# Selective-scan stage of a six-stage network: rows of C through DRAM instead of TensorE and ScalarE

## The chip, the cores and the metric

The kernel runs on one core of a Trainium2 chip. The metric is the time of one execution in device microseconds (us); the median of three runs is compared. The engines are TensorE (PE in the profile, with its weight loads as PEld), VectorE (DVE), ScalarE (ACT), GpSimd (POOL) and SyncE (SP, which here only issues DMAs).

## What is computed

Six stages work on a tensor x of 2 sequences of 1,024 tokens by 256 channels: a grouped feed-forward, attention, the grouped feed-forward again, a routed feed-forward, a Mamba layer, and the routed feed-forward again. Only the Mamba layer is touched. Its core, from the reference:

```python
def step(h, inp):
    d_t, B_t, C_t, x_t = inp
    dA = jnp.exp(d_t[..., None] * A)
    h = h * dA + d_t[..., None] * B_t[:, None, :] * x_t[..., None]
    y_t = jnp.sum(h * C_t[:, None, :], axis=-1)
    return (h, y_t)
```

There are 512 channels with 16 states each. B and C (16 rows each) come from a projection of x after its convolution; the step size delta is a softplus of another projection. The output is y plus a skip term, times silu(z), projected back to 256 channels and added to x.

## The kernel before

**Tiling.** The stage goes over four chunks (`CHS`) of 512 tokens, two per sequence. In a chunk, 64 products (`U`) are made in the order state by state: a step is one of 16 states, and each has four tiles g (128 channels by 512 tokens); j is the place in the chunk (0 to 63). So there are 64 steps and 256 tiles g.

**One step.** TensorE puts row n of B on all 128 partitions by a matmul with a picking matrix into the bank `bankBC` (`b_on_all`, L2237). VectorE multiplies it into delta times x for all four tiles at once (`state_inputs`, L2635). Then TensorE puts row n of C into the same bank (`c_on_all`, L2241), which has to wait for VectorE to be done with B, and ScalarE copies it out of the bank into one of two buffers `call` (`c_to_sbuf`, L2483), since GpSimd reads SBUF. Only after that copy may the next `b_on_all` overwrite the bank.

**One tile.** ScalarE makes the decay exp(delta A) into one of two PSUM banks (`decay`, L2476; it waits until the scan two tiles back has read the bank), VectorE runs the scan (`scan`, L2648) into one of six buffers `h` (HR), GpSimd multiplies by C into one of four buffers `hc` (HCR, L2184), and TensorE adds that up over the states in `bankY` with an identity matrix (`ysum`, L2257). In the first chunk of a sequence ScalarE also keeps the last column of every state (`keep_last`, L2468); the first scan of the second chunk waits for all of them.

**Order.** All of this is written out by hand as one queue per engine, each running strictly in order. ScalarE's loop over g does: decay(g+1), keep_last(g-1), at j%4 == 3 `c_to_sbuf` of the next step, then the jobs. TensorE's does: the B or C matmul, a job, `ysum(g-2)`. VectorE's does scan(g), and at j%4 == 2 `state_inputs` of the next step. The jobs prepare the next chunk while this one is scanned, by the place j: tables `PE_JOBS`, `ACT_JOBS`, `POOL_JOBS` and `DVE_JOBS`. On ScalarE these are: x at j = 2 to 11, convolution at 15 to 30, the silus at 31 (with three decays made ahead into SBUF, `decay_ahead`), the projection to B, C and the step size at 40 ("dbl"), softplus pieces at 42 to 56, z at 55 to 63. The last chunk has no jobs apart from the output products of the chunk before.

**Small tiles.** B and C leave their PSUM bank on ScalarE at j = 40 (`take_bc`) in a bf16 form for the picking matmuls and as float32 `raw_bc`, from which GpSimd takes the rest (`left_of_hi`). The tile `e` (`exp_minus_abs`) holds pieces of the softplus; `xpad` (`x_with_history`) holds x of the next chunk with three columns of history, read by the convolution.

## Time and profile before

| | |
|---|---|
| runs | 2423.44, 2427.85, 2431.72 us |
| median | 2427.85 us |
| the profiled execution's own time | 2422.2 us |
| its span in the profile | 2420.5 us |
| Mamba stage in it | about 1665 to 2240 us |
| loop over the 256 tiles | 1711.7 to 2233 us |
| TensorE's mean granted clock | 0.962 of 2.4 GHz |
| busy over the span | PE 90%, DVE 71%, ACT 48%, POOL 48% |

The stages follow each other behind a barrier, so the span is the sum of the stages, and inside a stage the engine that waits least sets the pace. A row of the timeline shows when an instruction started, how long it took and, in brackets, how long the engine had sat idle before it and who ended that. The windows view gives busy time per engine over a stretch: the stretch less the busy time is the idle time.

### The profile page before, as it was taken

Reading aid. Unit: us, or ns where it says so; the run is one execution under the profiler, and the core shown is the slowest. Engines: PE = TensorE matmul, PEld = TensorE weight load, DVE = VectorE, ACT = ScalarE, POOL = GpSimd, SP = SyncE. Lnnn points to the kernel's source line nnn. Section 1 sums busy time; section 2 is a strip of 40 time slices with the busy share of each in tenths; the row PEclk is TensorE's granted clock in tenths of the full one; section 3 lists DMA queues with packets and bytes.
Section 4 is the critical chain, followed back from the end, with each engine's and each line's share of the span. In section 5 each row is a group of like instructions: output and inputs, shape, how many; then the busy total and the mean of one; then the engine's idle time right before and its main releaser. Section 6 shows DMA issues by size and latency. Waiting matters only on the chain. (4 is left out here: it accounts for less than half of the span.)

```text
span 2420.5 us, 35676 instructions
## 1 busy us (share of the span) xinstructions
PE 2171.7 (90%) x11902; PEld 1649.6 (68%) x11932; DVE 1726.6 (71%) x3396; ACT 1156.7 (48%) x2272; POOL 1166.6 (48%) x1035
## 2 busy tenths in 40 slices
PE   6999889999999999999969998998888989877798
PEld 5778768888888888888857877785323334333587
DVE  6454467777776777677664544877898999898776
ACT  4333255555555555555443333423674656653431
POOL 2222365666565666566321222431476776776242
PEclk9999989999999999999989999998899999889899
DMA  3000100000000000000020000101000000000101
GB/s 109 1 1 1 50 13 1 4 12 10 1 14 2 10 1 1 2 1 1 1 75 1 1 1 16 33 7 30 1 1 0 0 1 0 1 0 0 35 21 35
DMA packets 26169, 30.04 MB, mean 12 GB/s; under 512 B 5745, under 2 KB 23409, under 8 KB 25986
## 3 DMA queue, kind: packets, MB, share of 16 engines
q1 hardware_dynamic: 25986, 27.73, 3.6%
q8 instruction: 98, 1.61, 0.3%
q14 instruction: 85, 0.70, 0.1%
HBM read 25.63 MB, written 2.10 MB: 11 GB/s over the span
## 5 line engine op out<-in xcount | busy, mean ns | idle before, releaser
L2184 POOL TENSOR_TENSOR mamba_state_times_C<-mamba_state,mamba_C_on_all 128x512 f32<-128x512 f32 x256 | 340.2, 1349 | 163.0 <-DVE mamba_state L2648 117.2
L1610 POOL TENSOR_SCALAR attn_prob<-attn_prob,attn_inv_row_sum,attn_step_gate 128x256 f32<-128x256 f32 (+7 forms) x256 | 210.6, 824 | 253.6 <-DVE attn_inv_row_sum L1932 251.3
L103 POOL TENSOR_TENSOR gffn_hiddenT_lo<-gffn_gate_up,gffn_hiddenT_hi 128x512 fp32r<-128x512 f32 x88 | 114.2, 1298 | 400.9 <-ACT gffn_hiddenT_hi L820 400.4
L1838 ACT CAST attn_probT_hi<-banks 128x512 fp32r<-128x512 f32 (+3 forms) x384 | 172.2, 484 | 236.0 <-PE banks L1727 236.0
L2257 PE MATMUL banks<-mamba_state_times_C,all_ident 128*128 128x512 f32 x512 | 273.9, 636 | 6.9 <-POOL mamba_state_times_C L2184 5.4
L103 DVE TENSOR_TENSOR attn_probT_lo<-banks,attn_probT_hi 128x512 fp32r<-128x512 f32 (+3 forms) x384 | 200.2, 549 | 58.9 <-ACT attn_probT_hi L1838 57.3
L1925 DVE TENSOR_REDUCE attn_row_max<-banks 128x1 f32<-128x256 f32 (+7 forms) x256 | 192.3, 751 | 65.9 <-PE banks L1718 63.1
L1830 ACT ACTIVATE attn_prob<-banks,attn_minus_max 128x256 f32<-128x256 f32 (+7 forms) x256 | 192.3, 751 | 39.0 <-DVE attn_minus_max L1927 38.4
L2476 ACT ACTIVATE banks<-mamba_delta,mamba_A 128x512 f32<-128x512 f32 x244 | 168.2, 691 | 66.5 <-DVE mamba_state L2648 64.8
L107 PE MATMUL banks<-attn_probT_hi,attn_v_hi 128*128 128x256 f32 (+1 forms) x640 | 184.5, 288 | 15.5 <-DVE attn_probT_lo L103 15.5
L1727 PE MATMUL banks<-all_ident,attn_prob 128*128 128x128 f32 x1152 | 173.5, 278 | 17.8 <-DVE attn_probT_lo L103 17.8
L2257 PEld LDWEIGHTS banks<-mamba_state_times_C,all_ident 128*128 128x128 f32 x512 | 98.3, 200 | 125.2 <-issue 70.0
L108 PE MATMUL banks<-attn_probT_lo,attn_v_hi 128*128 128x256 f32 (+1 forms) x640 | 180.8, 282 | 0.0
L109 PE MATMUL banks<-attn_probT_hi,attn_v_lo 128*128 128x256 f32 (+1 forms) x640 | 180.1, 281 | 0.0
L828 ACT ACTIVATE gffn_silu_gate<-banks 128x512 f32<-128x512 f32 x88 | 52.4, 597 | 255.6 <-PE banks L755 255.3
L2648 DVE TENSOR_TENSOR_SCAN mamba_state<-banks,mamba_last_state,mamba_state_input 128x512 f32<-128x512 f32 x122 | 148.8, 1270 | 14.8 <-ACT banks L2476 9.2
L2648 DVE TENSOR_TENSOR_SCAN mamba_state<-banks,mamba_state_input 128x512 f32<-128x512 f32 x122 | 143.1, 1211 | 22.3 <-ACT banks L2476 19.1
L1727 PEld LDWEIGHTS banks<-all_ident,attn_prob 128*128 128x128 f32 x1152 | 129.7, 143 | 33.5 <-issue 14.3
L904 DVE TENSOR_TENSOR gffn_gate_up<-gffn_silu_gate,banks 128x512 f32<-128x512 f32 x88 | 60.3, 685 | 124.5 <-ACT gffn_silu_gate L828 124.5
L2635 DVE TENSOR_TENSOR mamba_state_input<-mamba_delta_x,banks 128x2048 f32<-128x2048 f32 x64 | 145.0, 2265 | 2.3 <-PE banks L2237 2.2
L107 PEld LDWEIGHTS banks<-attn_probT_hi,attn_v_hi 128*128 128x128 f32 x640 | 122.5, 191 | 21.7 <-DVE attn_probT_lo L103 14.6
L108 PEld LDWEIGHTS banks<-attn_probT_lo,attn_v_hi 128*128 128x128 f32 x640 | 122.8, 192 | 0.0
(406 smaller groups left out, 6543.3 us busy)
## 6 DMA issues: line engine op xcount, KB each, us to landing
rffn_w<-in_f_w SPq DMA_DIRECT2D x16, 256.0 KB, 2.8
gffn_raw_w<-in_f_gate_proj_w SPq DMA_DIRECT2D x2, 1408.0 KB, 6.4
gffn_raw_w<-in_f_up_proj_w SPq DMA_DIRECT2D x2, 1408.0 KB, 9.4
gffn_raw_w<-in_f_down_proj_w SPq DMA_DIRECT2D x2, 1408.0 KB, 7.2
all_x<-in_x SPq DMA_DIRECT2D x4, 512.0 KB, 11.1
attn_wq<-in_at_wq SPq DMA_DIRECT2D x4, 512.0 KB, 3.9
attn_wo<-in_at_wo SPq DMA_DIRECT2D x4, 512.0 KB, 3.9
rffn_w<-in_f_w SPq DMA_DIRECT2D x16, 128.0 KB, 2.7
```

Source lines behind the costliest of these rows:

```text
L103: return eng.tensor_tensor(lo, value, hi.bitcast(F32), ALU.subtract)
L107: pe.matmul(out, lhs[0], rhs[0], start=start, stop=False)
L108: pe.matmul(out, lhs[0], rhs[1], start=False, stop=False)
L109: return pe.matmul(out, lhs[1], rhs[0], start=False, stop=stop)
L1610: pl.tensor_scalar(pr, pr, rden[:, n:n + 1], step_gate[:, b, i, h:h + 1], ALU.mult, ALU.mult).then_inc(s_sp, 1)
L1727: ins = pe.transpose(turn[part % 2][:, j * P:(j + 1) * P], prob[:, n % PB, (lo + j) * P:(lo + j + 1) * P], consts["ident"][:, :])
L1830: act.activation(prob[:, n % PB, 0:(i + 1) * P], score[n % 2][:, 0:(i + 1) * P], ACT.Exp, bias=ntop[:, n:n + 1], scale=SCALE, accum_out=de ...
L1838: act.copy(pT.hi[:, lo:lo + width, i % TB * P:(i % TB + 1) * P], turn[part % 2][:, 0:width * P].rearrange("p (j q) -> p j q", j=width)).th ...
L1925: dve.tensor_reduce(top[:, n:n + 1], score[n % 2][:, 0:(i + 1) * P], AX.X, ALU.max).then_inc(s_mx, 1)
L2184: pl.tensor_tensor(hc[:, g % HCR, :], h[:, g % HR, :], call[:, g // C % 2, :], ALU.mult).then_inc(s_hc, 1)
L2257: pe.matmul(bankY[c][:, :], consts["ident"][:, :], hc[:, g % HCR, :], start=False, stop=True, skip_group_check=True).then_inc(s_y, 1)
L2648: dve.tensor_tensor_scan(h[:, g % HR, :], decay_bank(g)[:, :], inp[:, step % 2, c, :], first, ALU.mult, ALU.add).then_inc(s_h, 1)
```

## The change

- C no longer goes through TensorE and ScalarE. `c_on_all`, `c_to_sbuf` and the waits on them are gone (64 matmuls, 64 copies).
- `raw_bc` has two buffers. SyncE's queue, after the eight weight loads, now has a loop over the 64 steps: at the first step of a chunk it stores the 16 rows of C (16 x 512 float32, 32 KB) to a DRAM tensor and waits for that; then for each step it loads one row of it onto all 128 partitions (256 KB written) into one of three buffers `call`, each with a semaphore of its own. The load of a step waits until GpSimd has finished with the step three before.
- GpSimd's product waits for that load's semaphore.
- On TensorE, `b_on_all(step+2)` stands where `c_on_all(step+1)` stood, and waits for `state_inputs(step+1)` alone.
- To make room in SBUF, `e` is no tile of its own but a view of `xpad` behind the history columns. This brings two waits on ScalarE (x of the next chunk waits for the last use of `e`; the first piece of the softplus waits for the history to be kept), and the first `keep_history` is issued earlier, ahead of the z copies.

```diff
-        e = pool.sb("exp_minus_abs", [P, C, BLK])
+        e = xpad[:, :, HIST:]
...
+                for step in range(CHS * S):
+                    ch, n = step // S, step % S
+                    if n == 0:
+                        sp.wait_ge(s_br, ch + 1)
+                        sp.dma_start(c_rows[ch * S:ch * S + S, :], raw_bc[S:2 * S, ch % 2, :]).then_inc(s_cr, 16)
+                        sp.wait_ge(s_cr, 16 * ch + 16)
+                    if step >= CB:
+                        sp.wait_ge(s_hc, (step - CB + 1) * C)
+                    sp.dma_start(call[:, step % CB, :],
+                                 c_rows[step:step + 1, :].broadcast_to([P, BLK])).then_inc(s_Cs[step % CB], 16)
...
-                    pl.wait_ge(s_Cs, g // C + 1)
+                    pl.wait_ge(s_Cs[g // C % CB], (g // C // CB + 1) * 16)
...
                     if step:
-                        pe.wait_ge(s_Cs, step)
+                        pe.wait_ge(s_db, step)
...
-                        if j == 0 and ch:
-                            c_on_all(step)
-                        if j == 1 and ch:
+                        if j == 1:
                             b_on_all(step + 1)
-                        if j % C == 0 and j:
-                            b_on_all(step + 1) if step % S < S - 1 or ch < CHS - 1 else None
-                        if j % C == C - 1 and j < U - 1:
-                            c_on_all(step + 1)
+                        if j % C == C - 1 and j < U - 1 and step + 2 < CHS * S:
+                            b_on_all(step + 2)
...
+                        if k:
+                            act.wait_ge(s_q, k * C)
...
+                    if c == 0 and k + 1 < CHS:
+                        act.wait_ge(s_hi, k + 2)
...
-                    if j == 0 and ch:
-                        c_to_sbuf(g // C)
...
-                    if j % C == C - 1 and j < U - 1:
-                        c_to_sbuf(g // C + 1)
```

ScalarE's queue before, tiles g = 3 to 8 of the first chunk (L2476 decay, L2468 the kept column, L2483 the copy of C, L2384 the x job):

```order
L2476 ACTIVATE banks<-mamba_delta,mamba_A 128x512
L2468 COPY mamba_last_state<-mamba_state 128x1
L2483 COPY mamba_C_on_all<-banks 128x512
L2476 ACTIVATE banks<-mamba_delta,mamba_A 128x512
L2468 COPY mamba_last_state<-mamba_state 128x1
L2476 ACTIVATE banks<-mamba_delta,mamba_A 128x512
L2468 COPY mamba_last_state<-mamba_state 128x1
L2384 COPY mamba_x_with_history<-banks 128x512
```

The same stretch after the change (L2485 decay, L2477 the kept column, L2389 the x job):

```order
L2485 ACTIVATE banks<-mamba_delta,mamba_A 128x512
L2477 COPY mamba_last_state<-mamba_state 128x1
L2485 ACTIVATE banks<-mamba_delta,mamba_A 128x512
L2477 COPY mamba_last_state<-mamba_state 128x1
L2485 ACTIVATE banks<-mamba_delta,mamba_A 128x512
L2477 COPY mamba_last_state<-mamba_state 128x1
L2389 COPY mamba_x_with_history<-banks 128x512
```

The copy between two decays is gone, and with it the only wait there for TensorE; the rest keeps its order.

TensorE's queue before, from the x job at j = 6 (L2202) to j = 9 (L2257 is `ysum`, L2241 C, L2237 B):

```order
L2202 MATMUL banks<-mamba_xT,mamba_in_proj_w 128x512 x2
L2257 MATMUL banks<-mamba_state_times_C,all_ident 128x512
L2241 MATMUL banks<-mamba_BC_parts,mamba_row_pick 128x512
L2257 MATMUL banks<-mamba_state_times_C,all_ident 128x512
L2237 MATMUL banks<-mamba_BC_parts,mamba_row_pick 128x512
L2257 MATMUL banks<-mamba_state_times_C,all_ident 128x512
L2202 MATMUL banks<-mamba_xT,mamba_in_proj_w 128x512 x2
```

And after (L2216 the x job, L2266 `ysum`, L2251 B):

```order
L2216 MATMUL banks<-mamba_xT,mamba_in_proj_w 128x512 x2
L2266 MATMUL banks<-mamba_state_times_C,all_ident 128x512
L2251 MATMUL banks<-mamba_BC_parts,mamba_row_pick 128x512
L2266 MATMUL banks<-mamba_state_times_C,all_ident 128x512 x2
L2216 MATMUL banks<-mamba_xT,mamba_in_proj_w 128x512 x2
```

The B matmul of the step after next stands one tile earlier, in the place of C.

## Rows read from the trace of the kernel before

**Rows 1.** Windows: us; busy (count) PE, PEld, DVE, ACT, POOL; clock; DMA; the chunks.

```profile
1711.70:1843.00 131.30, 111.51 (x244) 42.21 (x244) 119.87 (x88) 85.29 (x188) 94.67 (x70) 0.93 0.00 0
1843.00:1975.00 132.00, 117.04 (x265) 47.58 (x266) 116.89 (x88) 73.92 (x113) 88.70 (x67) 0.91 0.00 0
1975.00:2108.00 133.00, 120.36 (x289) 50.43 (x288) 121.90 (x95) 83.50 (x179) 95.42 (x72) 0.96 0.00 1
2108.00:2232.00 124.00, 93.23 (x212) 35.41 (x211) 120.93 (x93) 58.29 (x86) 85.55 (x67) 0.93 0.00 0
```

**Rows 2.** Waits in the loop, 1711.7 to 2233: total us, times, longest.

```profile
ACT mamba_C_on_all L2483 <- PE banks L2241: 137.3, 61, 7.3
DVE mamba_state L2648 <- ACT banks L2476: 28.2, 26, 3.0
```

**Rows 3.** Timeline around a stall of the first chunk, x jobs.

```profile
1731.08 0.58 ACT L2483 COPY mamba_C_on_all<-banks 128x512 f32<-128x512 f32 x1 [5.36 <-PE banks L2241]
1731.56 0.70 ACT L2476 ACTIVATE banks<-mamba_delta,mamba_A 128x512 f32<-128x512 f32 x1
1732.29 2.41 DVE L2648 TENSOR_TENSOR_SCAN mamba_state<-banks,mamba_state_input 128x512 f32<-128x512 f32 x2 [2.90 <-ACT banks L2476]
```

**Rows 4.** Timeline where the second chunk starts.

```profile
1843.19 0.39 PE L2241 MATMUL banks<-mamba_BC_parts,mamba_row_pick 96*128 96x512 bf16 x1 [2.25 <-DVE mamba_state_input L2635]
1843.62 0.58 ACT L2483 COPY mamba_C_on_all<-banks 128x512 f32<-128x512 f32 x1 [3.53 <-PE banks L2241]
1844.73 0.18 ACT L2468 COPY mamba_last_state<-mamba_state 128x1 f32<-128x1 f32 x1
1845.00 1.28 DVE L2648 TENSOR_TENSOR_SCAN mamba_state<-banks,mamba_last_state,mamba_state_input 128x512 f32<-128x512 f32 x1 [1.86 <-issue]
```

**Rows 5.** Timeline, VectorE: one stall of each further kind.

```profile
1860.13 2.29 DVE L2635 TENSOR_TENSOR mamba_state_input<-mamba_delta_x,banks 128x2048 f32<-128x2048 f32 x1 [2.21 <-PE banks L2237]
1947.01 1.28 DVE L2648 TENSOR_TENSOR_SCAN mamba_state<-banks,mamba_last_state,mamba_state_input 128x512 f32<-128x512 f32 x1 [3.03 <-ACT banks L2476]
1782.99 3.47 DVE L2648 TENSOR_TENSOR_SCAN mamba_state<-banks,mamba_state_input 128x512 f32<-128x512 f32 x3 [1.82 <-issue]
```

**Rows 6.** Groups of instructions in the loop: count, then busy us and mean ns.

```profile
L2483 ACT COPY mamba_C_on_all<-banks 128x512 f32<-128x512 f32 x64 | 37.4, 585 | 137.3 <-PE banks L2241 137.3
L2184 POOL TENSOR_TENSOR mamba_state_times_C<-mamba_state,mamba_C_on_all 128x512 f32<-128x512 f32 x256 | 340.2, 1349 | 163.0 <-DVE mamba_state L2648 117.2 <-PE banks L2257 23.1 <-ACT mamba_C_on_all L2483 21.4
L2384 ACT COPY mamba_x_with_history<-banks 128x512 f32<-128x512 f32 x12 | 7.0, 585 | 2.3 <-PE banks L2202 2.3
L2635 DVE TENSOR_TENSOR mamba_state_input<-mamba_delta_x,banks 128x2048 f32<-128x2048 f32 x64 | 145.0, 2265 | 2.3 <-PE banks L2237 2.2
L2648 DVE TENSOR_TENSOR_SCAN mamba_state<-banks,mamba_last_state,mamba_state_input 128x512 f32<-128x512 f32 x122 | 148.8, 1270 | 14.8 <-ACT banks L2476 9.2 <-issue 5.6
L2648 DVE TENSOR_TENSOR_SCAN mamba_state<-banks,mamba_state_input 128x512 f32<-128x512 f32 x122 | 143.1, 1211 | 22.3 <-ACT banks L2476 19.1 <-issue 3.1
```

**Rows 7.** The page's DMA issues: KB each, median us to landing.

```profile
rffn_w<-in_f_w SPq DMA_DIRECT2D x16, 256.0 KB, 2.8
gffn_raw_w<-in_f_gate_proj_w SPq DMA_DIRECT2D x2, 1408.0 KB, 6.4
```

**Rows 8.** Timeline before the loop: VectorE's statistics, during and after weight loads; first kept history.

```profile
1665.77 1.05 DVE L2578 BATCH_NORM_STATS2 mamba_bn_stats<-all_x 128x6 f32<-128x256 f32 x3
1671.86 2.70 DVE L2670 BATCH_NORM_STATS2 mamba_bn_stats<-all_x 128x6 f32<-128x256 f32 x8
1707.48 0.21 ACT L2401 COPY mamba_x_with_history<-mamba_x_with_history 128x12 f32<-128x12 f32 x1
```

**Rows 9.** Windows view, shorter stretches (columns as in Rows 1).

```profile
1843.00:1880.00 37.00, 31.96 (x71) 13.30 (x72) 30.14 (x25) 14.98 (x25) 18.83 (x15) 0.91 0.00 1
1975.00:2012.00 37.00, 33.63 (x81) 13.90 (x80) 34.29 (x29) 18.88 (x43) 23.37 (x19) 1.00 0.00 1
2145.00:2170.00 25.00, 19.20 (x38) 6.69 (x37) 25.00 (x20) 12.76 (x20) 18.65 (x16) 0.86 0.00 0
```

More of the change, by code:

```diff
@@ L2423, in take_bc @@
                     act.copy(bc3[0:2 * S, k % 2, :], bank[0:2 * S, :]).then_inc(s_bh, 1)
-                    act.copy(raw_bc[:, :], bank[0:2 * S, :]).then_inc(s_br, 1)
+                    if k >= 2:
+                        act.wait_ge(s_hc, (k - 1) * U)
+                    act.copy(raw_bc[:, k % 2, :], bank[0:2 * S, :]).then_inc(s_br, 1)
                 def take_mid(k):
@@ L2477, in decay @@
                                    scale=a[:, j % C, j // C:j // C + 1]).then_inc(s_dA, 1)
-                def c_to_sbuf(step):
-                    act.wait_ge(s_C, step + 1)
-                    if step >= 2:
-                        act.wait_ge(s_hc, (step - 1) * C)
-                    act.copy(call[:, step % 2, :], bankBC[:, :]).then_inc(s_Cs, 1)
                 act.wait_ge(s_var, 1)
```

25 lines of the change are left out of this document (11 added, 14 removed).

## The prediction

> **What bounds the kernel now.** I first looked for the loop in the timeline, then cut it into its four chunks with the windows view, then read the waits, and last the timeline around each idle stretch of the engine that waits least. In every chunk that engine is VectorE: 119.87 busy of 131.30 us, 116.89 of 132.00, 121.90 of 133.00, 120.93 of 124.00 [rows 1]. That is 479.6 us busy in the 520.3 us of the four windows, or 521.3 us from the first input product to the last gate, so VectorE has 41.7 us of idle time; nothing that leaves VectorE's own instructions alone can bring more. The change alters none of them in number. TensorE looks nearly as busy, but its matmuls overlap, and it waits for VectorE often. GpSimd mostly waits for scans: 117.2 us [rows 6]. So the question is which of VectorE's 41.7 us hang on C.
>
> The waits show the link. ScalarE waited 137.3 us, 61 times and up to 7.3 us at once, for the C matmul [rows 2]. Most of that costs nothing; what costs is the decay queued behind the copy. VectorE waited 28.2 us for decays [rows 2] and 5.6 + 3.1 = 8.7 us for "issue", both in front of scans [rows 6]. The stall at 1732.29 shows how [rows 3]: TensorE is still working through x products and sums when C is wanted; ScalarE's copy starts at 1731.08, after 5.36 us of waiting for it; the decay at 1731.56; the scan at 1732.29, after 2.90 us idle. The decay needed nothing of C: it needed an earlier scan, long over.
>
> **The change part by part.** VectorE's timeline has 35 idle stretches of 0.29 us and more in the loop, 40.0 us in all. I sorted them by what ends them.
>
> 1. x jobs: three stalls as in [rows 3], 2.90, 2.79 and 2.67 us, one per chunk with jobs. Without the copy ScalarE goes straight to the decay, and its x job behind that was ready. All 8.4 us go. Next in line would be GpSimd (six buffers of state and four of products lie between VectorE and the sums), which stood waiting for C itself there.
> 2. Start of a sequence's second chunk: twice 1.86 us, booked as "issue". ScalarE's queue has the copy of C first, then a decay, then the last kept column, which the first scan needs [rows 4]. The copy waits for the input product (2.27 us, [rows 6]) and the C matmul; the decay behind it (0.70 us as in [rows 3]) and the kept column (0.18) then fit beside the input product. 3.7 us go, and 0.66 us at the very first step for the same reason: 4.4 us.
> 3. A late B: 2.21 us once [rows 5]. B's matmul moves a tile earlier and loses the wait for ScalarE. 2.2 us go.
> 4. Convolution jobs: stalls of 0.98, 0.98, 0.67 and 0.63 us, of the pattern of [rows 3] with a convolution job between the copy and the decay. The first three stand behind a copy of C and go, 2.6 us; the last stands behind the building of diagonals and stays.
> 5. Softplus jobs, j = 40 to 58: 18 stalls, 15.9 us, the longest of 3.03 us [rows 5]. Here ScalarE also has one to three instructions of a job between two decays. At j = 43, 47 and 51 the job follows the copy; without it, the job starts while VectorE is in its input product and is covered. At j = 40 three copies from PSUM (3 x 0.585 = 1.8 us by the copies in [rows 6]) stand before a decay whatever happens to C, and I leave about 0.8 us per chunk; near 1947 TensorE is late as well, and I leave 1.5 us. Bounds: none to all of the 15.9; taken 12.0, since 14 of the 18 have the copy ahead of them.
> 6. Silu jobs: 1.82 [rows 5], 1.30 and 0.69 us, where ScalarE runs two silus and two table loads. They stay, as do 1.19 us in which GpSimd held the state buffers, and 0.9 us at the end for the last sums.
>
> Gone: 8.4 + 4.4 + 2.2 + 2.6 + 12.0 = 29.6 us. Left: about 12 us.
>
> **What is added.** (a) 64 loads of 256 KB. A weight load of that size lands in 2.8 us [rows 7]. A load is issued when GpSimd ends the step three before, and is wanted two whole steps later: VectorE's own work in a step is 2.27 + 4 x 1.21 = 7.1 us [rows 6], so the lead is at least 14.2 us, five times the landing. At a chunk's start the store (32 KB) and its wait stand ahead of the loads in SyncE's queue. They are reached at j = 52, when the rows have been in SBUF since j = 40; the first load of the chunk is free to go at j = 56 and wanted at j = 64. With 2.8 us for each of store and load that is 6 us against two steps and more. What is queued behind them on SyncE is only further loads. No row shows this traffic beside the scan. The nearest are VectorE's statistics [rows 8]: 0.35 us each while 1 MB of weights was landing, 0.34 after. That is 4% at most, and loads would be in flight for 2.8 of some 7.7 us of a step, so the bounds are 0 and 0.04 x 0.36 x 480 = 7 us; taken 0, since a group of three holds more of its last instruction's tail than one of eight. (b) `e` inside `xpad`. ScalarE writes 128x512 of `xpad` in 585 ns and of the unpadded `call` in 585 ns [rows 6], so the wider row pitch costs nothing on it, and I take the same for VectorE and GpSimd. The new waits: x at j = 2 needs GpSimd's job of j = 58 before, and softplus at j = 42 needs history kept at j = 30 or 32; that is eight and ten tiles' distance, and GpSimd trails by one to two. Cost 0. Before the loop the history copy of 0.21 us [rows 8] stands ahead of the step sizes' chain instead of beside it: +0.2 us. (c) TensorE loses 64 matmuls, ScalarE 37.4 us of copies [rows 6]; neither is the bound, so this is worth only what is counted above.
>
> **A second-order loss.** With VectorE's pauses gone, TensorE and GpSimd lose time to catch up. The stall of 1.19 us already is of that kind. I give back 2.4 us (two more such). Sum: 29.6 - 2.4 - 0.2 = **27 us**. Against the profiled execution: span 2420.5 - 27 = 2393.5, its own time 2422.2 - 27 = 2395. The median of the runs lies 5.7 us above that execution, so 2427.85 - 27 = **2401 us**, 1.1% less. The 0.3% that a measurement of this kernel can tell from no change is 7.3 us, so "faster" needs a time below 2420.6.
>
> **Rivals.**
>
> *The next wait takes over.* GpSimd's product waits for TensorE's sums (23.1 us, [rows 6]) and the scan for a state buffer. If that chain is what limits the x and softplus stretches once C is gone, items 1, 3 and 5 yield a third of their 22.6 us instead of 20: 7.5 + 4.4 + 2.6 = 14.5 us, time 2413. For it: TensorE was 117 of 132 us busy in the second chunk, at clock 0.91. Against: the chain has ten buffers of slack, TensorE gets less to do, and its worst lateness was in front of C.
>
> *TensorE's clock falls; slower.* In the same jobs, 37 us long, VectorE idled 6.86 us in a chunk at clock 0.91 and 2.71 us at 1.00 [rows 9]. Clock 0.91 means 18% of the stretch, 6.7 us, at 1.2 GHz instead of 2.4, so a microsecond at the low clock cost 4.15/6.7 = 0.62 us in such a stretch. To eat the 27 us and 7.3 more, 55 us more of it would be needed; the loop's mean clock is 0.93 [rows 1], which is 14% or 73 us at the low level. So the rival decides from a mean clock of about 0.88 down; at 0.85 it is 156 us, 83 more, +52 - 27 = +25 us, 2453. For it: TensorE waits for the input products (2.25 us in [rows 4]) with fewer matmuls between the waits. Against: at 0.86 in the last chunk, without jobs, VectorE was busy 25.00 of 25.00 us [rows 9], and an engine that falls behind has no pauses that would lower its clock. The Trainium skill (TensorE: Matmul & The Clock Gate, Part 1) says that the clock falls to 1.2 GHz when TensorE has been idle and rises with sustained work; by that rule, taking 64 matmuls away speaks for this rival, and its time would be the 2453 just worked out.
>
> *C comes too late; slower.* If the row is read by one of the 16 DMA engines instead of all, its rate is bounded by [rows 7]: 1408 KB in 6.4 us on 16 is 13.8 KB/us on one, 18.6 us for a load. That is above the 14.2 us of lead and above a step, and the loop would take 64 x 18.6 = 1190 us, some 670 more, 3100 in all. The point from which it decides is a landing of about 14 us. Against: the destination has 128 partitions as the weight loads have. The Trainium skill (DMA: Bandwidth & Descriptors, "Why a DMA increments its semaphore by 16 and not by 1") says that the number of engines is the largest up to 16 that divides the slowest dimension of both sides; a broadcast row has 128 there, so by that page all 16 work and the forecast stands.
>
> *C was never in the way.* If the decays are held by the jobs, whose bank TensorE fills, ScalarE waits for those in place of C, and only items 2 and 3 come: 6.6 us, 2421, within 0.3%. Against: in [rows 3] the decay behind the copy started with the copy's end, with no job between them.
>
> **How the numbers follow.** Forecast (gain 20 to 38 us) 0.72; next wait takes over (8 to 20 us) 0.13; never in the way 0.07; clock 0.05; late C 0.03. The high end of the gain is all but the silus' 3.8 us: 38 us, 2390. The low end reaches into the second case, to 2418, which leaves out 0.15 to 0.2. Faster by over 0.3%: 0.72 + 0.13 = 0.85, plus 0.01; within: 0.06; slower: 0.08.
>
> **What would show it.** In the profile after: VectorE busy about 480 us in a loop of 492 to 497 us; its wait for decays down from 28.2 to 5 us or less; the chunk-start stalls of 1.86 us gone; silu stalls of 1 to 2 us still there; ScalarE's waits in the loop now for scans; 64 loads landing in 3 to 5 us; no wait of GpSimd for a DMA but perhaps the first. The prediction is wrong if VectorE's own busy time grows by more than 5 us, if GpSimd waits for DMAs, if waits for a late `ysum` or state buffer exceed 10 us, or if the loop's clock is under 0.88.

## The result, and the profile after

| | before | changed kernel |
|---|---|---|
| median of 4 runs each, same chip | 2428.07 us | 2395.24 us |
| lowest to highest | 2423.44 to 2431.72 | 2391.90 to 2401.37 |
| ratio to before, 95% interval | | 0.9869 [0.9841, 0.9896] |
| profiled execution: its time, its span | 2422.2, 2420.5 us | 2391.9, 2390.2 us |
| loop, first input product to last gate | 519.99 us | 492.35 us |

The change saves 1.3%. The forecast was 2401 us, 1.1% less, with a range of 2390 to 2418. Of the 30.3 us by which the span is shorter, 27.6 lie in the loop. The other 2.7 lie outside it: the first input product starts at 1708.9 instead of 1711.7, and 2.9 us were there already when this stage began (1662.01 against 1664.92), from stages that the change doesn't touch. The median came 5.8 us below the forecast: 0.6 us of that from the loop, 2.7 from outside it, and 2.5 because the profiled execution now lies 3.3 us below its median and not 5.9. So the loop is what the forecast is judged by.

Windows view of the changed kernel: the loop, then its four chunks (columns as in [rows 1]).

```profile
1708.90:2201.30 492.40, 420.48 (x942) 172.37 (x941) 481.47 (x361) 268.56 (x501) 360.48 (x274) 0.94 0.10 33
1708.90:1830.00 121.10, 104.19 (x224) 40.28 (x224) 117.30 (x87) 76.56 (x170) 91.79 (x69) 0.94 0.11 33
1830.00:1950.00 120.00, 107.94 (x251) 45.45 (x250) 116.94 (x87) 65.40 (x96) 86.79 (x67) 0.94 0.11 34
1950.00:2074.00 124.00, 113.41 (x264) 48.24 (x263) 120.79 (x92) 74.54 (x158) 93.07 (x70) 0.95 0.10 35
2074.00:2202.00 128.00, 95.63 (x209) 39.05 (x210) 126.43 (x98) 52.06 (x77) 88.83 (x70) 0.92 0.09 31
```

The same view of the kernel before, the loop in one window.

```profile
1711.70:2231.70 520.00, 441.87 (x1007) 175.36 (x1007) 479.59 (x361) 301.01 (x566) 364.35 (x274) 0.93 0.00 0
```

VectorE is busy for 481.5 of 492.4 us, where it was 479.6 of 520.0. So its idle time went from 40.4 to 10.9 us, 29.5 less, and its own work grew by 1.9 us: 29.5 - 1.9 = 27.6. The clock (the last column but two) is 0.94, against 0.93. DMA moves 33 GB/s where there was nothing.

Waits in the loop of the changed kernel (total us, times, longest).

```profile
ACT banks L2485 <- DVE mamba_state L2646: 187.4, 163, 4.7
POOL mamba_state_times_C L2198 <- DVE mamba_state L2646: 104.1, 62, 13.2
PE banks L2251 <- DVE mamba_state_input L2633: 57.1, 33, 4.4
POOL mamba_state_times_C L2198 <- PE banks L2266: 34.3, 37, 3.2
DVE mamba_state L2646 <- ACT banks L2485: 9.6, 10, 2.0
ACT mamba_x_with_history L2389 <- PE banks L2216: 8.9, 8, 2.1
```

ScalarE's 137.3 us of waiting for C [rows 2] is gone; ScalarE now waits mostly for scans: it is ahead of VectorE and held by the decay's bank. The scan's wait for decays fell from 28.2 us [rows 2] to 9.6. GpSimd waits 34.3 us for TensorE's sums, where it waited 23.1 [rows 6]: that side became later, not earlier. TensorE's 57.1 us of waiting for the input product are not new either. The kernel before had such a wait at the same place in the queue, for the matmul of C:

```profile
PE banks L2241 <- DVE mamba_state_input L2635: 62.8, 41, 4.3
```

Groups of VectorE's instructions in that loop (count, busy us and mean ns, idle before).

```profile
L2646 DVE TENSOR_TENSOR_SCAN mamba_state<-banks,mamba_last_state,mamba_state_input 128x512 f32<-128x512 f32 x122 | 148.0, 1261 | 2.9 <-ACT banks L2485 2.6
L2646 DVE TENSOR_TENSOR_SCAN mamba_state<-banks,mamba_state_input 128x512 f32<-128x512 f32 x122 | 141.3, 1202 | 7.0 <-ACT banks L2485 6.9
L2611 DVE TENSOR_TENSOR mamba_delta_x<-mamba_delta,mamba_x_conv 128x1024 f32<-128x1024 f32 x6 | 10.7, 1781 | 0.0
```

The scans are no slower for the loads: 1261 and 1202 ns against 1270 and 1211 [rows 6]. What grew most is the product of step size and x, from 7.2 to 10.7 us for six; the same group in the kernel before:

```profile
L2613 DVE TENSOR_TENSOR mamba_delta_x<-mamba_delta,mamba_x_conv 128x1024 f32<-128x1024 f32 x6 | 7.2, 1194 | 0.0
```

The page's DMA issues (KB each, median us to landing).

```profile
mamba_C_on_all<-mamba_C_rows SPq DMA_DIRECT2D x64, 256.0 KB, 3.1
```

**Stall by stall.** I listed VectorE's idle stretches of 0.25 us and more in both loops and sorted them as the prediction did. The last column is a second profile of the same changed kernel (the run `again` below).

| item of the prediction | idle before | idle after | gone | forecast gone | idle in again |
|---|---|---|---|---|---|
| 1 x jobs (j = 12) | 8.4 | 3.6 | 4.8 | 8.4 | 7.6 |
| 2 start of a second chunk, first step | 4.4 | 0 | 4.4 | 4.4 | 0 |
| 3 late B | 2.2 | 0 | 2.2 | 2.2 | 0 |
| 4 convolution jobs | 3.3 | 0.4 | 2.9 | 2.6 | 0.4 |
| 5 softplus jobs | 15.9 | 5.6 | 10.4 | 12.0 | 4.6 |
| 6 silu jobs | 3.8 | 0 | 3.8 | 0 | 0 |
| state buffers held | 1.2 | 0 | 1.2 | 0 | 0 |
| last sums | 0.9 | 0.3 | 0.6 | 0 | 0.4 |

The total that was forecast (29.6 us gone, 2.4 given back) and the total that came (29.5 less idle, 1.9 more busy) agree; items 1 and 6 do not, and they missed in opposite directions. Of item 1 the first profile is the milder one: stalls of 1.63 and 1.96 us and none in the second chunk, against 3.01, 2.60 and 1.96 us in again, where only 0.8 of the 8.4 us are gone. One of the stalls that stayed, in the timeline of the changed kernel:

```profile
1727.28 0.59 ACT L2389 COPY mamba_x_with_history<-banks 128x512 f32<-128x512 f32 x1 [1.81 <-PE banks L2216]
1727.76 0.70 ACT L2485 ACTIVATE banks<-mamba_delta,mamba_A 128x512 f32<-128x512 f32 x1
1728.49 1.22 DVE L2646 TENSOR_TENSOR_SCAN mamba_state<-banks,mamba_state_input 128x512 f32<-128x512 f32 x1 [1.63 <-ACT banks L2485]
```

It has the form of [rows 3], with ScalarE's own x job in the place of the copy of C: the job waits 1.81 us for TensorE's x product, and the decay queues behind it. In [rows 3] that job stood behind the copy and found its product ready (it starts at 1732.27, without idle time); without the copy ScalarE reaches it earlier. So the copy was not the only thing there that waited for TensorE: the x job does too. TensorE's timeline in the same place shows why the x products come late:

```profile
1716.90 0.61 PE L2251 MATMUL banks<-mamba_BC_parts,mamba_row_pick 96*128 96x512 bf16 x1 [1.88 <-DVE mamba_state_input L2633]
1717.30 3.08 PE L2216 MATMUL banks<-mamba_xT,mamba_in_proj_w 128*128 128x512 f32 x4
1725.37 1.88 PE L2216 MATMUL banks<-mamba_xT,mamba_in_proj_w 128*128 128x512 f32 x4
```

B's matmul waits for an input product, and the x products are queued behind it. The four after the wait take 3.08 us, at a granted clock of 0.59 from 1717.30 to 1720.20, and four later ones 1.88, at 1.00.

The silu stall [rows 5, the third row] is gone. Timeline of the changed kernel in the same place:

```profile
1767.04 1.28 ACT L2411 ACT_TABLE_LOAD   x1
1773.48 1.28 DVE L2646 TENSOR_TENSOR_SCAN mamba_state<-mamba_decay_ahead,mamba_state_input 128x512 f32<-128x512 f32 x1
1774.68 3.42 DVE L2646 TENSOR_TENSOR_SCAN mamba_state<-banks,mamba_state_input 128x512 f32<-128x512 f32 x3
```

The table load ahead of the silus starts at 1767.04, 3.62 us after the input product of its step (1763.42). In the kernel before it started at 1775.62, 5.85 us after the same product (1769.77), since the copy of C of j = 31, with 1.42 us of waiting for the matmul, stood ahead of it in ScalarE's queue. The 2.23 us between the two are more than the stall of 1.82. Below, e4_order and e2_copy bear this out.

The start of the second chunk has no stall left. VectorE goes from the input product straight into the scan, where it had idled 1.86 us [rows 4]:

```profile
1830.24 2.25 DVE L2633 TENSOR_TENSOR mamba_state_input<-mamba_delta_x,banks 128x2048 f32<-128x2048 f32 x1
1832.54 1.28 DVE L2646 TENSOR_TENSOR_SCAN mamba_state<-banks,mamba_last_state,mamba_state_input 128x512 f32<-128x512 f32 x1
```

### The profile page after: what moved, and what is told of

Same layout as the page of the kernel before. It is cut to its first block and busy times, and to the rows that moved or that the text cites. A ratio compares the mean times of both kernels' runs of the same rounds, so it can differ in the third digit from the quotient of the medians.

```text
span 2390.2 us, 35525 instructions
## 1 busy us (share of the span) xinstructions
PE 2150.7 (90%) x11868; PEld 1643.6 (69%) x11868; DVE 1727.9 (72%) x3396; ACT 1124.4 (47%) x2208; POOL 1162.1 (49%) x1035
## 3 DMA queue, kind: packets, MB, share of 16 engines
HBM read 42.41 MB, written 2.23 MB: 19 GB/s over the span
## 5 line engine op out<-in xcount | busy, mean ns | idle before, releaser
L2266 PE MATMUL banks<-mamba_state_times_C,all_ident 128*128 128x512 f32 x512 | 263.2, 629 | 11.7 <-POOL mamba_state_times_C L2198 10.7
L2485 ACT ACTIVATE banks<-mamba_delta,mamba_A 128x512 f32<-128x512 f32 x244 | 168.1, 690 | 188.5 <-DVE mamba_state L2646 187.4
L1925 DVE TENSOR_REDUCE attn_row_max<-banks 128x1 f32<-128x256 f32 (+7 forms) x256 | 192.0, 750 | 65.7 <-PE banks L1718 62.8
L107 PE MATMUL banks<-attn_probT_hi,attn_v_hi 128*128 128x256 f32 (+1 forms) x640 | 184.6, 288 | 15.5 <-DVE attn_probT_lo L103 15.5
L2266 PEld LDWEIGHTS banks<-mamba_state_times_C,all_ident 128*128 128x128 f32 x512 | 97.9, 199 | 145.0 <-issue 91.3
L2646 DVE TENSOR_TENSOR_SCAN mamba_state<-banks,mamba_last_state,mamba_state_input 128x512 f32<-128x512 f32 x122 | 148.0, 1261 | 2.9 <-ACT banks L2485 2.6
L2646 DVE TENSOR_TENSOR_SCAN mamba_state<-banks,mamba_state_input 128x512 f32<-128x512 f32 x122 | 141.3, 1202 | 7.0 <-ACT banks L2485 6.9
```

What stands on the lines that cost most here:

```text
L107: pe.matmul(out, lhs[0], rhs[0], start=start, stop=False)
L1925: dve.tensor_reduce(top[:, n:n + 1], score[n % 2][:, 0:(i + 1) * P], AX.X, ALU.max).then_inc(s_mx, 1)
L2266: pe.matmul(bankY[c][:, :], consts["ident"][:, :], hc[:, g % HCR, :], start=False, stop=True, skip_group_check=True).then_inc(s_y, 1)
L2646: dve.tensor_tensor_scan(h[:, g % HR, :], decay_bank(g)[:, :], inp[:, step % 2, c, :], first, ALU.mult, ALU.add).then_inc(s_h, 1)
```

## The experiments

The theory: the gain comes from ScalarE's wait for the C matmul, with decays queued behind it; not from the copy's own 0.585 us, nor from the 64 matmuls, nor from the loads, which cost nothing. Rivals: it is ScalarE's busy time; it is TensorE's work; the loads cost something that a larger gain hides; B's earlier place does part of it. Each kernel was profiled once. In these profiles the first statistics of the Mamba stage start anywhere from 1662 to 1673 us, by what the stages before it took, so the loops are compared first and the medians beside them. "Loop" is from the first input product to the last gate of the profiled execution, "idle" is loop less VectorE's busy time, the clock is the loop's.

| kernel | median us | ratio [95%] | loop | idle | clock |
|---|---|---|---|---|---|
| before | 2428.07 | 1 | 520.0 | 40.4 | 0.93 |
| the change | 2395.24 | 0.9869 [0.9841, 0.9896] | 492.4 | 10.9 | 0.94 |
| again: the change, unaltered | 2399.06 | 0.9888 [0.9855, 0.992] | 495.0 | 13.7 | 0.94 |
| e1_wait: ScalarE waits, copies nothing | 2414.32 | 0.9973 [0.9949, 0.9997] | 510.5 | 28.9 | 0.93 |
| e2_copy: ScalarE copies, waits for nothing | 2405.22 | 0.9911 [0.9883, 0.9939] | 495.4 | 14.1 | 0.93 |
| e3_bplace: B a tile later, as before | 2390.62 | 0.985 [0.9817, 0.9884] | 486.2 | 5.9 | 0.98 |
| e11_blater: B two tiles later | 2393.34 | 0.9854 [0.9822, 0.9886] | 487.6 | 7.1 | 0.97 |
| e12_pewait: as e3, but TensorE waits where the change has B | 2395.39 | 0.9871 [0.984, 0.9902] | 492.4 | 10.5 | 0.94 |
| e5_pe: B's matmul twice | 2394.86 | 0.9873 [0.9847, 0.99] | 495.7 | 14.1 | 0.94 |
| e9_dma: every load twice | 2396.08 | 0.9872 [0.9848, 0.9895] | 494.3 | 13.1 | 0.93 |
| e7_cb2: two C buffers, not three | 2398.47 | 0.9891 [0.9858, 0.9924] | 495.3 | 14.0 | 0.94 |
| e6_cb1: one C buffer | 2471.83 | 1.0192 [1.0165, 1.0218] | 566.0 | 76.4 | 0.91 |
| e4_order: before, copy of C later in ScalarE's queue | 2410.98 | 0.9943 [0.9924, 0.9962] | 504.8 | 24.1 | 0.95 |
| e10_tile: before, with `e` inside `xpad` | 2428.54 | 1.0024 [1.0005, 1.0043] | 525.5 | 43.6 | 0.92 |

Each ratio is against runs of the kernel before that shared the call (medians 2422.04 for again, e1, e2, e3; 2423.64 for e4 to e7; 2422.17 for e9 to e12).

**again.** The changed kernel unaltered, as the base that the edits are read against.

> The changed kernel unaltered, as the measure for the runs beside it on the same chip. Expected 0.987 of the kernel before.

The loop took 494.97 us here and 492.35 in the first profile. So two executions of one kernel differ by 2.6 us in the loop, and a difference of that size, up to about 3 us, is read as none.

**e1_wait and e2_copy: the wait without the copy, the copy without the wait.** Both put something into ScalarE's queue at the places of the old copy. e1 brings the wait back, against B's matmul, which in this kernel stands where the matmul of C waited:

```
@@ e1_wait
-                        if j == 1:
+                        if j == (0 if ch else 1):
...
+                    if j == 0 and ch:
+                        act.wait_ge(s_B, g // C + 2)
...
+                    if j % C == C - 1 and j < U - 1 and g // C + 2 < CHS * S:
+                        act.wait_ge(s_B, g // C + 3)
@@ e2_copy
...
+                    if j % C == C - 1 and j < U - 1:
+                        if g // C:
+                            act.wait_ge(s_spent, g // C)
+                        act.copy(spent[:, :], win[:, 0, 0:BLK]).then_inc(s_spent, 1)
```

> The changed kernel, in which ScalarE again waits at the 63 places of the old copy of C for the matmul that TensorE makes there (now B's), but copies nothing; at a chunk's start B's matmul stands one tile earlier so that the wait has the old object. If the cost was the wait in ScalarE's queue ahead of the decays (my theory), 18 to 25 us of the 28 us gained are lost again: about 0.995 to 0.998 of the kernel before, with stalls of VectorE for decays near 25 us and those of 1.86 us at two chunk starts back. If it was ScalarE's 37 us of copying, or TensorE's 64 matmuls, nothing is lost: 0.987.

> The changed kernel, in which ScalarE makes a copy of 128x512 float32 at the same 63 places, from a weight tile to a spare one, so that it has the old work and waits for nobody. If the wait was the cost, only the places where ScalarE is also busy with jobs lose something: 0 to 6 us, ratio 0.987 to 0.990. If the work was the cost, it loses 20 us or more: 0.995 or above.

Windows view and waits of e1_wait, the loop:

```profile
1709.40:2219.90 510.50, 427.21 (x943) 172.54 (x941) 481.54 (x361) 269.06 (x501) 360.61 (x274) 0.93 0.10 32
...
ACT banks L2485 <- PE banks L2251: 39.0, 11, 7.0
DVE mamba_state L2650 <- ACT banks L2485: 22.9, 13, 4.9
DVE mamba_state L2650 <- issue: 4.5, 4, 1.4
```

Windows view of e2_copy, the loop:

```profile
1718.30:2213.70 495.40, 421.98 (x943) 172.24 (x941) 481.34 (x361) 301.61 (x564) 360.95 (x274) 0.93 0.11 33
```

e1 loses 15.5 us of loop against again, 18.1 against the first profile, out of the 27.6 that the change won, with ScalarE as little busy as in the changed kernel (269 us). e2 has all of ScalarE's old busy time (302 us) and loses 0.4 us of loop, which is none. So of the two it is the wait. But 15.5 us is less than the 18 to 25 expected, and e1's loop is still 9.5 us shorter than that of the kernel before. No run has the copy behind the wait, with the next B matmul waiting for the copy as it did before, so what part of the 9.5 us hangs on that stays open. e2's ratio, 0.9911, lies just above the 0.987 to 0.990 expected, and its median is 6 us above again's; in its profile these 6 us lie ahead of the stage (first statistics at 1671.9 against 1665.7), and the loop is as long. In e1 the stalls at the x jobs grow from 3.01, 2.60 and 1.96 us in again to 4.92, 3.30 and 3.66, and those of [rows 4] come back, 1.38 us each. Timeline where its second chunk starts:

```profile
1837.13 2.26 DVE L2637 TENSOR_TENSOR mamba_state_input<-mamba_delta_x,banks 128x2048 f32<-128x2048 f32 x1
1839.44 0.39 PE L2251 MATMUL banks<-mamba_BC_parts,mamba_row_pick 96*128 96x512 bf16 x1 [0.73 <-DVE mamba_state_input L2637]
1839.87 0.69 ACT L2485 ACTIVATE banks<-mamba_delta,mamba_A 128x512 f32<-128x512 f32 x1 [2.26 <-PE banks L2251]
1840.49 0.18 ACT L2477 COPY mamba_last_state<-mamba_state 128x1 f32<-128x1 f32 x1
1840.76 1.28 DVE L2650 TENSOR_TENSOR_SCAN mamba_state<-banks,mamba_last_state,mamba_state_input 128x512 f32<-128x512 f32 x1 [1.38 <-issue]
```

Without the copy the same chain costs 1.38 us of VectorE's time instead of 1.86. The 0.48 us between them is about the copy's length (0.585), so here the copy seems to count, in a chain that VectorE waits for.

**e4_order: can the gain be had without DRAM?** The kernel before, with the copy of C moved one tile later in ScalarE's queue (diff against the kernel before):

```
-                    if j == 0 and ch:
-                        c_to_sbuf(g // C)
...
-                    if j % C == C - 1 and j < U - 1:
+                    if j == SILU_AT:
...
+                    elif j % C == 0 and g and j != SILU_AT + 1:
+                        c_to_sbuf(g // C)
```

> The kernel before, with ScalarE's copy of C one tile later in its queue: behind the next decay and kept column instead of ahead of them (except ahead of the silus, where it stays). C still goes over TensorE and ScalarE. If the wait ahead of the decay was the cost, moving it brings a good part of the gain without any DMA: 12 to 22 us, 0.991 to 0.995 of the kernel before. If C's way over TensorE itself, or the load on it, was the cost, about 1.000.

Windows view and waits of e4_order, the loop:

```profile
1709.40:2214.20 504.80, 431.30 (x1007) 174.95 (x1007) 480.69 (x361) 298.99 (x566) 366.93 (x274) 0.95 0.00 1
...
ACT mamba_C_on_all L2483 <- PE banks L2241: 23.2, 20, 2.2
DVE mamba_state L2648 <- ACT banks L2476: 18.0, 15, 2.0
```

ScalarE's wait for C fell from 137.3 us [rows 2] to 23.2, the longest from 7.3 to 2.2, with every instruction still there. The loop is 15.2 us shorter, 55% of the change's 27.6, and the whole kernel 0.57% faster, where the change brings 1.1 to 1.3%. So about half of what DRAM buys was a matter of where the wait stood. Ahead of the silus this edit leaves the copy where it was, and there the three silu stalls are still 1.83, 0.70 and 1.31 us. e2, with a copy there that waits for nothing, has none of them, and e1, with a wait and no copy, has 1.14 and 0.63 us. So C's wait made them.

**e3_bplace, e11_blater, e12_pewait: the place of B's matmul.** The change also moves B's matmul from the first tile of a step to the last tile of the step before. e3 puts it back, e11 puts it one tile later still, and e12 has e3's place with a wait of TensorE, which issues nothing, at the change's place:

```
@@ e3_bplace
+                b_on_all(1)
...
-                        if j == 1:
+                        if j == 1 and ch:
+                            b_on_all(step + 1)
+                        if j % C == 0 and j and step + 1 < CHS * S:
                             b_on_all(step + 1)
-                        if j % C == C - 1 and j < U - 1 and step + 2 < CHS * S:
-                            b_on_all(step + 2)
@@ e12_pewait, on top of that
+                        if j % C == C - 1 and j < U - 1:
+                            pe.wait_ge(s_db, step + 2)
@@ e11_blater, in place of that
+                        if j % C == 1 and g > 1 and step + 1 < CHS * S:
...
```

> The changed kernel with B's matmul back at its old place, one tile later, and without its old wait for ScalarE. My item 3 says 2 us: 0.987 to 0.989. If the earlier B is what freed VectorE, 8 us or more are lost, 0.990 or above, with VectorE waiting for B.

> The changed kernel with B's matmul two tiles later than there, one later than in e3_bplace: at the second tile of the step before the one that needs it. TensorE then hardly waits for the input product: clock 0.97 to 1.0 and a loop of 483 to 487 us, 0.983 to 0.986, if TensorE is never more than two tiles late. If it is, VectorE waits for B in each such step: over 490 us.

> The kernel of e3_bplace (B's matmul one tile later) with one wait more on TensorE: at the place where B's matmul stands in the changed kernel it waits for the input product as that matmul does, but issues nothing there. Work and order are those of e3_bplace, whose loop took 486 us at a mean granted clock of 0.98, against 492 to 495 us at 0.94 in the changed kernel. If what B's place costs is TensorE's wait for VectorE (TensorE idles there, its clock falls, and x products and sums come late), this gives the changed kernel's loop again: 491 to 496 us, clock 0.93 to 0.95, ratio 0.987 to 0.989. If it is the place of the matmul itself, the loop stays at 486 us: 0.985.

Windows view and waits of e3_bplace, the loop:

```profile
1718.90:2205.00 486.10, 414.32 (x943) 162.19 (x943) 480.24 (x361) 268.16 (x501) 363.87 (x274) 0.98 0.11 34
...
PE banks L2251 <- DVE mamba_state_input L2634: 19.1, 21, 3.0
POOL mamba_state_times_C L2198 <- PE banks L2266: 8.5, 10, 1.3
DVE mamba_state L2647 <- ACT banks L2486: 4.7, 7, 1.4
```

The same of e12_pewait:

```profile
1711.90:2204.30 492.40, 418.92 (x943) 171.36 (x943) 481.87 (x361) 268.52 (x501) 361.44 (x274) 0.94 0.11 33
...
PE banks L2266 <- DVE mamba_state_input L2636: 29.8, 14, 3.1
PE banks L2216 <- DVE mamba_state_input L2636: 15.3, 5, 3.4
POOL mamba_state_times_C L2198 <- PE banks L2266: 32.2, 32, 3.2
```

With B back in its place TensorE waits 19.1 us for the input product instead of 57.1, GpSimd 8.5 us for TensorE instead of 34.3, the scans 4.7 us for decays instead of 9.6, and the clock is 0.98 instead of 0.94. Of the stalls at the x jobs one of 0.43 us is left. Neither value that was expected came (0.987 to 0.989, or 0.990 and more): the kernel got faster. Seven kernels wait at the change's place (the change, again, e2, e5, e7, e9, e12): their loops are 492.4 to 495.7 us, clock 0.93 or 0.94. Two don't (e3, e11): 486.2 and 487.6 us, clock 0.98 and 0.97. In whole times the intervals of e3 and of the change overlap; beside again, on the same chip in the same call, e3's median is 0.35% lower. e12 tells what about the place costs: the matmul itself stands where e3 has it, only the wait is at the change's place, and the loop, the clock and the waits are back (492.4 us, 0.94, 32.2 us of GpSimd for TensorE). In whole times e12 and e3 are not told apart (2395.39 and 2390.62 us, intervals that overlap); this rests on the loops of nine profiles. TensorE runs its queue in order. At that wait it has sums and x products queued behind, whose inputs are ready; it idles, the loop's granted clock is 0.94 instead of 0.98, and the work behind comes late. How much of the 6 us is the clock and how much the lateness, the runs don't separate.

e3 has the lowest median of all kernels run and is faster than the kernel before by 1.5%; e11 is about its equal: VectorE waits for a late B twice there (1.15 and 1.31 us), and the loop is 1.4 us longer, within what two executions differ by.

**e5_pe: TensorE's work.** B's matmul is issued twice, so TensorE has its 64 short matmuls back, at no new wait.

```
+                    pe.matmul(bankBC[:, :], pick[:, n:n + 1].broadcast_to([6 * S, P]), bc3[:, ch % 2, :], start=True, stop=True)
```

> The changed kernel with every B matmul made twice, so that TensorE has the 64 matmuls back, at the place of the old C matmul, and nobody waits for them but through its queue. If TensorE's load is no part of the gain: 0 to 3 us, 0.987 to 0.988. If TensorE's lateness carried the gain: 8 us or more, 0.990 or above.

Loop 495.7 us beside 495.0 of again, TensorE 431 us busy instead of 420. That 64 matmuls fewer run on TensorE is worth nothing measurable here.

**e6_cb1 and e7_cb2: the lead of the loads.** `CB = 3` becomes 1 and 2.

```
@@ e6_cb1
-        CB = 3
+        CB = 1
@@ e7_cb2
-        CB = 3
+        CB = 2
```

> The changed kernel with one buffer of C instead of three: a load is issued when GpSimd is done with the step before, so that its landing (3.1 us median in the profile) is fully exposed to GpSimd. The pace is then GpSimd's four products (4 x 1.3 us) and the landing with its issue, about 8.6 to 9.0 us a step: 64 x 8.8 = 563 us of loop against 492, 70 us more, 1.014 to 1.020. If GpSimd's buffers absorbed it, nothing.

> The changed kernel with two buffers of C: one step of lead, 7.1 us and more, against a landing of 3.1 us. Expected no loss, 0.987. If landings are often late (over 7 us), GpSimd waits for DMA and 5 us or more are lost.

With two buffers nothing changes: loop 495.3 us, no wait for a DMA. With one, the load is issued when GpSimd ends a step and wanted by the next product. Waits of e6_cb1, the loop:

```profile
POOL mamba_state_times_C L2198 <- DMA mamba_C_on_all<-mamba_C_rows: 162.6, 51, 4.2
```

That is 3.2 us a time, the landing of 3.1. GpSimd waited 162.6 us and the loop lost 71.0 against again. The rest came out of GpSimd's other waits: for scans 47.6 us instead of 105.6, for TensorE's sums 0.4 instead of 34.3. This is the price of no lead, and it would have made the kernel 1.9% slower than before.

**e9_dma: the price of the traffic.** Each load of C is issued twice, the second into a spent buffer.

```
+                    if step:
+                        sp.wait_ge(s_spent, 16 * step)
+                    sp.dma_start(spent[:, :], c_rows[step:step + 1, :].broadcast_to([P, BLK])).then_inc(s_spent, 16)
```

> The changed kernel with every load of a row of C made twice, the second into a spare buffer: 256 KB more per step, 66 GB/s in the loop instead of 33. I took 0 us for what the loads cost the engines, with a bound of 7 us. If 0: VectorE's scans keep their mean of 1.20 and 1.26 us and the ratio stays at 0.987 to 0.989. If the loads slow SBUF accesses by a per cent each, scans are 1% longer and 5 to 7 us are lost.

Windows view by its numbers: 65 GB/s and a DMA share of 0.25 in the loop, where the change has 33 and 0.10. The page's DMA issues and the groups of e9_dma:

```profile
mamba_C_on_all<-mamba_C_rows SPq DMA_DIRECT2D x64, 256.0 KB, 3.6
mamba_spent<-mamba_C_rows SPq DMA_DIRECT2D x64, 256.0 KB, 4.3
...
L2652 DVE TENSOR_TENSOR_SCAN mamba_state<-banks,mamba_last_state,mamba_state_input 128x512 f32<-128x512 f32 x122 | 148.0, 1261 | 3.3 <-ACT banks L2491 2.9 <-DVE mamba_state_input L2639 0.2
L2652 DVE TENSOR_TENSOR_SCAN mamba_state<-banks,mamba_state_input 128x512 f32<-128x512 f32 x122 | 141.3, 1202 | 8.9 <-ACT banks L2491 8.8
```

Twice the traffic, the same scans to the nanosecond, the same loop as again (494.3 us), the same ratio as the change. What one load costs beside the scan doesn't show.

**e10_tile: `e` inside `xpad`, alone.** The kernel before with only this part of the change (diff against the kernel before):

```
-        e = pool.sb("exp_minus_abs", [P, C, BLK])
+        e = xpad[:, :, HIST:]
...
+                        if k:
+                            act.wait_ge(s_q, k * C)
...
+                    if c == 0 and k + 1 < CHS:
+                        act.wait_ge(s_hi, k + 2)
...
+                keep_history(0)
...
-                keep_history(0)
```

> The kernel before with one part of the change alone: the tile of the softplus pieces lies in the padded tile of x, with its two new waits on ScalarE and the earlier first history copy. C goes the old way. I took 0.2 us: 1.000, within 0.998 to 1.002. If pitch or waits cost something, VectorE's idle time grows over 40.4 us and the ratio is above 1.002.

Windows view of e10_tile, the loop:

```profile
1711.80:2237.30 525.50, 445.70 (x1007) 178.81 (x1007) 481.86 (x361) 300.64 (x565) 362.59 (x274) 0.92 0.00 0
```

The ratio is 1.0024, just over the 1.002 that was expected at most, and its interval begins at 1.0005. The loop is 5.5 us longer: 2.3 us of VectorE's busy time, of the size of the 1.9 us that the changed kernel has more, and 3.2 us of idle time. The part before the loop is 0.1 us longer, where 0.2 was forecast. So the shared tile costs about a quarter of a per cent in the kernel before. The idle time is not the two new waits: in this loop ScalarE waits for TensorE and for scans, and for nothing else. It may be the difference of one execution.

The busy time can be followed. The product of step size and x takes 1685 ns in the mean, and one at a time it is either 1.19 us or more than 2. Timeline of one, before and in the changed kernel, with GpSimd's product beside it:

```profile
1828.04 1.19 DVE L2613 TENSOR_TENSOR mamba_delta_x<-mamba_delta,mamba_x_conv 128x1024 f32<-128x1024 f32 x1
1828.07 3.52 POOL L2184 TENSOR_TENSOR mamba_state_times_C<-mamba_state,mamba_C_on_all 128x512 f32<-128x512 f32 x2
...
1816.22 3.46 POOL L2198 TENSOR_TENSOR mamba_state_times_C<-mamba_state,mamba_C_on_all 128x512 f32<-128x512 f32 x2
1816.36 2.20 DVE L2611 TENSOR_TENSOR mamba_delta_x<-mamba_delta,mamba_x_conv 128x1024 f32<-128x1024 f32 x1
```

Where GpSimd's product starts 0.14 us ahead, VectorE's takes 2.20 us; where VectorE starts 0.03 us ahead, it takes 1.19. With `e` in `xpad`, GpSimd's job in front (the product that reads `e`) takes 2.08 us instead of 2.25, here and in e10 (2.07), so GpSimd's next product gets in first. Why that job is shorter stays open.

## Why the prediction was right, and where it wasn't

**The bound and the mechanism: right.** VectorE's idle time was the whole of what could be won, and 29.5 of 40.4 us of it went. (The prediction has 41.7 us: it ends the loop at 2233, and the last gate ends at 2231.7.) That more than half of the gain hung on ScalarE's wait for C, with the decay queued behind, is shown by e1_wait against e2_copy (15.5 us of loop lost for the wait, 0.4 for the copy) and by e4_order (15.2 us won by moving the wait alone).

**The sum: right in total, by terms that missed both ways.** 27.6 us in the loop against 27 forecast (25.0 by the profile of again). That the total fits so closely is luck: 5.2 us that items 1 and 5 did not bring were made up by 5.9 us that items 4 and 6, the state buffers and the last sums brought beyond the forecast. Three terms were off:

- Item 1, x jobs: 8.4 us forecast gone, 4.8 came in the first profile and 0.8 in that of again. The step that failed is "its x job behind that was ready". It was ready because the copy had held ScalarE for 5.36 us; with the copy gone ScalarE comes earlier and waits for the product itself, 1.81 us in the stall shown. It is the rival "the next wait takes over" in small. That rival held the next wait to be GpSimd's for TensorE; the next wait was ScalarE's own. The product is late because of the wait for the input product that stands ahead of it in TensorE's queue, in the place where the kernel before waited for it too (62.8 us, now 57.1). Before, this lateness was hidden behind that of C. Without a wait there, in e3_bplace, 0.43 us of stall is left at j = 12 in the first chunk and none in the others.
- Item 6, silu jobs: "they stay" failed, all 3.8 us went. The prediction took two silus and two table loads between decays as the cause, but did not look at what stood ahead of them in the queue: the copy of C of j = 31, with its wait of 1.42 us. Without it the silus begin 2.23 us earlier against VectorE's work, more than the longest of the three stalls. e4_order, which keeps that copy in its place, keeps the three stalls; e2_copy, without the wait, has none.
- Item 3, a late B: the 2.2 us went, but the earlier matmul that was given as a reason costs more than it brings. With B in its old place VectorE waits for no B either, if TensorE's wait for the input product is gone from the tile before (e3_bplace); with that wait it waits twice, 2.34 and 1.23 us (e12_pewait). So the earlier place only makes good what the wait at that place does, and the two together cost some 6 us of loop against e3. The prediction priced the move by what B's readers gain and not by what stands behind B in TensorE's queue.

Item 5 came at 10.4 us for 12.0, item 4 at 2.9 for 2.6, and item 2 as forecast. The 1.2 us of held state buffers and 0.6 of the 0.9 at the end went too, against "they stay". The loss of 2.4 us that was kept back for catching up did not come as pauses; 1.9 us of longer VectorE work took its place.

**The costs that were put at nothing.** The loads: right. They land in 3.1 us, no engine waits for them, and e9_dma bounds what they cost the scans at what two executions differ by. The bounds had been 0 to 7 us, and the value is the lower one. The Trainium skill (SBUF — State Buffer, "SBUF: two separate sides") says that engines and DMA reach SBUF by ports of their own and cannot contend; by that rule the 7 us should not have been in the range, and the trace agrees, with 1202 and 1261 ns at 33 and at 65 GB/s. The lead: right, with a step to spare, since two buffers do as well (e7_cb2) and one costs 71 us (e6_cb1). `e` inside `xpad`: forecast 0, measured 0.24% alone. That is the step (b) mis-sized, though small. It asked what the row pitch costs one instruction, and took ScalarE's answer for all. What changed was which of two engines comes first: VectorE's product of step size and x went from 1194 to 1781 ns. It reads only SBUF, as the scans with a decay kept in SBUF do, and those stand at 1566 to 1619 ns where scans with the decay in PSUM stand at 1202 to 1270, in either kernel. The same section of the Trainium skill says that a VectorE instruction with two inputs from SBUF and a GpSimd instruction that reads SBUF shut each other out, for the whole of whichever starts first. The trace agrees: 2.20 us where GpSimd's product starts first, 1.19 where VectorE's does. e6_cb1 has `e` in `xpad` as well, and its products take 1192 ns, so it is not the pitch. No run was made to test it by itself.

**The clock: the rival did not come, and yet the better version has a higher one.** The loop's clock went from 0.93 to 0.94, so "TensorE's clock falls" did not come; with 64 matmuls more (e5_pe) it is 0.94 as well. But the clock moved with TensorE's waits: 0.98 where B waits little, 0.94 where it waits at the change's place. The prediction's price of 0.62 us for a microsecond at the low clock is too high: of the 4.15 us of idle time that it compares, 1.86 are the stall at the chunk's start [rows 4], which it lays to the copy of C itself. The Trainium skill (TensorE: Matmul & The Clock Gate, Part 1) ties the fall to 1.2 GHz to an engine that has been idle. The trace agrees: 3.08 us for four x products after 1.88 us idle, at a granted clock of 0.59, and 1.88 us for four in a busy stretch, at 1.00.

**What would have shown it.** VectorE busy 481.5 (about 480), loop 492.4 (492 to 497), chunk-start stalls gone, ScalarE's waits now for scans, 64 loads at 3.1 us, no wait of GpSimd for a DMA: as said. Wait for decays 9.6 us and 12.6 in again (5 or less): missed, by item 1. Silu stalls still there: missed. Of the signs of a wrong prediction, waits for a late `ysum` did exceed 10 us: GpSimd's for the sums were 34.3 us, 11.2 more than before. That sign was badly drawn, since 23.1 us of such waits stood in the trace before and cost VectorE next to nothing; they go with the place of TensorE's wait (32.2 us in e12_pewait, 8.5 in e3_bplace).

Not tried: moving the x job a tile later with B in its old place, e3_bplace with `e` in a tile of its own, and the kernel before with the copy moved as in e4_order and the wait of TensorE moved as well.

## What to carry to other kernels

A wait in an in-order queue costs what is queued behind it, not how long it is: with ScalarE's 137 us of waiting for C went 27.6 us of loop, and more than half of that came by moving the wait a tile on, before any instruction was removed. So before one computes "the stalls behind X go", look at the next item in the same queue and ask whether it was ready only because X came late, and look also ahead of the stalls that seem to have another cause. And "earlier" is not free for a matmul that must wait: put it where its input is done, behind the work that is ready. When an instruction goes, ask also whether the wait that it needed stays behind for its successor, as TensorE's did here.

## What the runs showed of the hardware that was not expected

- The kernel whose matmul for B stood earlier in TensorE's queue was the slower one. Waits of 57.1 us for the input product went with a clock of 0.94 and a loop of 492.4 us, 19.1 us with 0.98 and 486.2; an empty wait without a matmul (e12_pewait) gave the same loop and clock as the matmul there.
- A row in DRAM spread over 128 partitions (256 KB) lands in 3.1 us, about as a weight load of that size [rows 7], and in 3.6 and 4.3 us where two are issued one after the other. 65 GB/s of such writes leave scans of 1202 and 1261 ns as they are.
- VectorE's product of two SBUF operands, 128x1024, took 1.19 us where it started 0.03 us before a GpSimd product and 2.20 us where it started 0.14 us after one: which engine comes first decides who pays, and a GpSimd job 0.17 us shorter was enough to turn it round.
